# Releasing the row buffers for the key gather behind the sort, instead of at the head of the score stage

## The diff under test

The five releases of the ring's places move from the head of `scores_vector` to the end of `sort_vector`. There they stand behind VectorE's wait for the last positions of the sort. That wait comes after the last read of `s.dst_row` by VectorE and after TensorE's last read of `s.ef`. GpSimd still waits for the sorted edges to be written and for the first part of the source numbers before it gathers.

```diff
@@ sort_vector
         place_edges(IT - 1, j)
     dve.wait_ge(s.pos_ready, G)
     dve.sem_inc(s.pos_ready, 1)
+    dve.sem_inc(m.rows_free.sem, J)
@@ scores_vector
     dve.sem_inc(s.edges_free, J)
     dve.sem_inc(s.q_read, 4)
     dve.sem_inc(s.terms_read, 2)
-    dve.sem_inc(m.rows_free.sem, J)
     dve.sem_inc(s.begun, 1)
```

## The program it belongs to

```python
xn = _layernorm(h, ln1_g, ln1_b)
q = (xn @ Wq + bq).reshape(n, H, DH)
k = (xn @ Wk + bk).reshape(n, H, DH)
v = (xn @ Wv + bv).reshape(n, H, DH)
ep = ef @ We + be
scores = jnp.einsum('ehd,ehd->eh', q[dst], k[src] + ep[:, None, :]) * scale
scores = scores * ew[:, None]
m = jax.ops.segment_max(scores, dst, num_segments=n)
ex = jnp.exp(scores - m[dst])
s = jax.ops.segment_sum(ex, dst, num_segments=n)
attn = ex / s[dst]
out = jax.ops.segment_sum(attn[:, :, None] * v[src], dst, num_segments=n)
```

## The kernel as it stood

| | before |
|---|---|
| time, median of 3 runs | 5407.18 us (5405.95 to 5412.4) |
| time of the profiled execution | 5407.09 us |
| its span | 5405.2 us |
| busy share of the span: PE / DVE / POOL / ACT | 68% / 66% / 55% / 43% |
| key gathers on POOL (L522), first and last start | 901.0 and 1449.9 us |

### One profiled run, no edit

The page is one execution under the profiler, slowest core; times in us unless marked ns, Lnnn a source line. Parts: engine busy times, 40 slices in busy tenths (PEclk is TensorE's granted clock), DMA queues, the critical chain, the costliest instruction groups (busy, mean ns, idle before and its releaser), DMA issues.

```text
span 5405.2 us, 82202 instructions
## 1 busy us (share of the span) xinstructions
PE 3649.8 (68%) x20638; PEld 3323.9 (61%) x20638; DVE 3560.5 (66%) x8189; ACT 2317.7 (43%) x5545; POOL 2978.0 (55%) x3142
## 2 busy tenths in 40 slices
PE   5798862666526565950788834578885888758887
PEld 3798761545415554740777724477874887758786
DVE  3865542777786555126688847478884788848887
ACT  3011112444324332541666620466654666456664
POOL 0177774777737773000777700177763777547773
PEclk9555556888758777985677766777776777767777
DMA  3233217777513332003666520266653666445663
GB/s 101 74 96 89 85 49 121 227 224 225 159 38 105 105 105 76 0 6 80 151 147 149 143 50 1 58 149 148 145 131 88 145 149 146 100 122 145 148 146 87
DMA packets 716945, 609.76 MB, mean 113 GB/s; under 512 B 471192, under 2 KB 611851, under 8 KB 715760
## 3 DMA queue, kind: packets, MB, share of 16 engines
q0 software_dynamic: 140800, 357.94, 24.4%
q1 hardware_dynamic: 575841, 248.42, 19.5%
HBM read 563.62 MB, written 42.34 MB: 112 GB/s over the span
## 4 chain that ended last, share of the span: by engine, by line
POOL 26%; PE 25%; DVE 17%; issue 15%; ACT 9%; DMA 3%; SPq 2%; DVEq 2%; ACTq 0%; POOLq 0%; PEldq 0%
POOL sb_rows L522 14%; PE bank_low L1994 11%; POOL sorted_edges L487 8%; DVE sb_sums L2093 5%; ACT sb_sel L1926 4%; PE bank_low L1264 3%; POOL sb_rows L1879 3%; PE bank_high L1978 2%; ACT sb_sel L1929 2%; PE bank_high L1535 2%; ACT sb_sums L1937 1%; PE bank_low L1546 1%; PE bank_high L1994 1%; POOL sb_h L1879 1%; PE bank_high L1264 1%
## 5 line engine op out<-in xcount | busy, mean ns | idle before, releaser
L1879 POOL DMA_INDIRECT sb_rows<-row_table,sb_src_i x1120 | 1058.9, 945 | 1371.9 <-DMA dst_table<-sb_w 1031.8
L1978 PE MATMUL bank_high<-sb_sums 128*128 128x4 f32 x3520 | 548.0, 282 | 246.9 <-DMA sb_sums<-dst_table 244.8
L1879 POOL DMA_INDIRECT sb_h<-row_table,sb_src_i x640 | 605.4, 946 | 195.1 <-issue 188.7
L1978 PEld LDWEIGHTS bank_high<-sb_sums 128*128 128x128 f32 x3520 | 529.4, 233 | 254.3 <-issue 230.4
L2093 DVE TENSOR_TENSOR sb_sums<-sb_sums,bank_low 128x256 f32 x1320 | 555.1, 421 | 190.5 <-PE bank_low L1994 73.5
L1994 PE MATMUL bank_low<-sb_sel,sb_rows 128*128 128x128 f32 x3360 | 600.5, 356 | 98.4 <-ACT sb_sel L1929 73.6
L1994 PEld LDWEIGHTS bank_low<-sb_sel,sb_rows 128*128 128x128 f32 x3360 | 574.2, 267 | 101.7 <-ACT sb_sel L1929 70.4
L1926 ACT ACTIVATE sb_sel<-sb_w 128x128 f32<-128x128 f32 x1760 | 555.3, 386 | 0.0
L522 POOL DMA_INDIRECT sb_rows<-v_table,sb_src_i x440 | 434.4, 987 | 213.0 <-issue 132.8
L522 POOL DMA_INDIRECT sb_rows<-k_table,sb_src_i x440 | 416.1, 946 | 193.9 <-issue 131.0
L487 POOL DMA_INDIRECT sorted_edges<-sb_sums x440 | 447.2, 1016 | 126.5 <-issue 117.2
(11 more groups left out here) (403 smaller groups left out, 7486.8 us busy)
## 6 DMA issues: line engine op xcount, KB each, us to landing
sb_sums<-q_table SPq DMA_DIRECT2D x440, 128.0 KB
sb_sums<-loc_rows SPq DMA_DIRECT2D x440, 128.0 KB
sb_rows<-in_dst_row SPq DMA_DIRECT2D x55, 512.0 KB, 3.8
sb_sums<-dst_table SPq DMA_DIRECT2D x1760, 2.0 KB
sb_edge<-run_flags SPq DMA_DIRECT2D x272, 84.0 KB
sb_rows<-row_table,sb_src_i POOLq DMA_INDIRECT x1120
sb_rows<-in_efT SPq DMA_DIRECT2D x55, 260.0 KB
row_table<-sb_h SPq DMA_DIRECT2D x4, 2843.8 KB
```

Of the source, the lines that this page charges most:

```text
L1879: pool.indirect_dma_start(out=ring_rows(m, t, 1)[:, 0, :], out_offset=None, in_=m.row_table[:, :], in_offset=bass.IndirectOffsetOnAxis(ap= ...
L1978: last = pe.matmul(f.reached[:, g * KF + k - CHUNKS[c][0], :], f.turned[:, g % 3, k, :], f.window[:, g % J, k, :], start=True, stop=True)
```

## Measured

Change in run time: -0.45%.

The kernel after the change takes 5383.51 us (median of 6 runs, 5379.82 to 5385.1); the kernel before, in 6 runs, 5406.57 us. The ratio is 0.9955, with a 95% interval of 0.9942 to 0.9968: 23 us less. The profiled execution took 5383.51 us, its span is 5381.7 us against 5405.2.

A forecast was written before the change was run, and what follows sets the result against it. The prediction took GpSimd's gather to bound the score stage at 10 us per group. The sixth group's 33 us gain less 7 us for DMA sharing gave 26 us, so 5381 us, within 5368 to 5395.

The forecast's parts named there:

- the gather bounds the stage: Score stage: GpSimd's gather sets the pace, 1.25 us per issue, 10 us per group; VectorE waits about 2 us per group.
- the time won is not the 55 us by which the gather starts earlier: Ring's 40 gathers run from about 847 to 897; not all 54 us are won, as the sixth group needs the first release.
- the first group ends on the query rows once its keys are there: VectorE's first group: query-row products end at 914.83, some 3.4 us follow, so the release falls near 918, not 922.
- What the gather costs the loads beside it: DMA sharing stretches field loads by some 9 us at most and flag stores a little; 7 us taken for both.
- The bound of 9 us: Field loads: the remaining 29 us stretch by 0.36/1.19 of them, some 9 us at most.
- the small field loads might suffer far more: Loads twice as long push the head 35 us or more, about 5410 us; chances 0.06 within 0.2%, 0.03 slower.
- 33 us expected without contention: Score stage: the sixth group's gathers begin at 918 instead of 951, a gain of 33 us before DMA sharing.

## Afterwards

### Why the prediction was right, and which term was too small

The change takes 23 us off (5383.51 against 5406.57 us, ratio 0.9955 with an interval of 0.9942 to 0.9968). The main cause: the score stage goes at the pace of GpSimd's gather, 10 us per group of eight tiles. The ring of row buffers holds five groups, so the sixth group's gathers are the first that need a place given back, and they start at 927.48 us instead of 951.07. The last key gather starts 23.6 us earlier too, and all that follows takes as long as before (3955.4 and 3955.3 us).

- **That the gather bounds the stage** was right. Once VectorE has caught up, near 1030 us, it waits some 2 us per group for keys again, as in the kernel before.
- **That the time won is not the 55 us by which the gather starts earlier** was right. It now starts at 845.75 instead of 901.01 us, but the ring is full after five groups, and GpSimd then waits 31.29 us for the first of them to be given back. With three of the five places released early the kernel took 5385.41 us, about as good as all five: the last two groups' gathers nearly fit into that wait, and the ring was full 2.2 us behind the first release (928.28 and 926.04 us). With two it took 5395.23 us: the ring was full only at 936.83 us, nearly 11 us behind the first release. So the sixth group starts at the later of two times, and a place released earlier than these need brings nothing.
- **That the first group ends on the query rows once its keys are there** was right, and put 1.3 us too long: 18 us from the head (the start of the score stage) to the first release were forecast, 16.7 were measured (910.01 to 926.70), against 21.9 before. The forecast took the query rows' timing from the kernel before, where gathers ran beside their loads. After the change GpSimd stands still there, and the first product with query rows starts 7.9 us behind the head instead of 9.4. In the three variants where gathers do run there (two or three places released early, or the gather held back until all fields are loaded) it starts 9.1 to 9.7 us behind the head, and the release comes 18.1 to 19.6 us behind it.
- **What the gather costs the loads beside it** was the mis-sized term. The head waits for the field loads and the flags made from them. Its slip was put at 7 us, on the view that the loads would stretch by at most some 9 us and the gather might give way instead. The slip is 11.2 us: 10.4 in the loads (39.85 us from the first part to the last instead of 29.45) and 0.8 in the flags stage. The gather did not give way, its issues kept their 1.25 us. With the gather held back until all fields were loaded, the loads took 29.44 us again, so it is the gather that stretched them. The bound of 9 us charged the gather's DMA share, 0.36/1.19, against the old length of the loads, the time of some 23 gathers; but the gathers go on while the loads stretch, and 31 of them started before the last fields were in. At that price, which makes 1.25 x 0.36/1.19 = 0.38 us for each gather, 31 of them make 11.7 us, an estimate; measured were 10.4 us, or 0.34 each, and 0.37 each where only 16 or 24 ran beside the loads (5.9 and 8.95 us). The price is no more than a rule of thumb, as the shares do not simply add up: beside each other the gathers' packets took 0.54 and the fields' 0.71, not 0.36 and 1.19.
- **That the small field loads might suffer far more**, taking twice as long and pushing the head by 35 us, was the forecast's way to no gain. It did not come: they took 1.35 times as long.

Together: 33 us expected without contention, less 7, gave 26 us; the trace shows 22.4 us from the first part of the source numbers to the sixth group (105.28 us became 82.85). The head's larger slip takes 4.2 us more, the earlier release behind the head gives 1.3 back, and the 0.8 us from the release to the next gather, which the sum left out, takes the rest. The forecast of 5381 us stands within 3 us of the measured 5383.51; that it is so close is in part luck, as these errors partly cancel.

The Trainium skill, page DMA: Bandwidth & Descriptors, section Issuing engines are not separate DMA queues, says that transfers started by different engines run on the same 16 DMA engines and interleave. The traces agree: loads issued by SyncE lost 10.4 us to gathers issued by GpSimd.

What stays open: why the gathers' packets take a larger share beside the field loads than alone is not shown. A start of the gather between the two that were run, so that the ring fills just as the first group is given back, was not tried. Started beside the loads the gather waits 31 us for the first release; started behind them it fills the ring 4.5 us after that release, which comes at 921.01 us, and the kernel took 5384.62 us.

### What to carry to other kernels

Prefetching into a ring wins only until the first place is given back: compare the time at which the ring is full with the time of the first release, and only the later of the two moves the end. Before starting a transfer early, look at the DMA share of what it will run beside. Here the share stood at 1.27 with the field loads alone and rose no further, and each gather made the loads 0.34 to 0.37 us longer; count the transfers that will run beside the stretched loads, not beside the old ones. When the producer bounds the stage, each microsecond by which its first refill of the ring starts earlier reaches the end of the stage, as long as the consumer is faster per group, here 7.75 against 10 us.

### What the runs showed of the hardware

- Loads of 16-byte fields keep the DMA engines as busy as far larger transfers do: a share of 1.19 at 27 GB/s, beside 1.01 at 291 GB/s in the first 50 us of the score stage of the kernel before. A gather of 128 rows of 1 KB beside them cost them 5.9 us for 16 gathers, 8.95 us for 24 and 10.4 us for 31, so 0.34 to 0.37 us each, while the gather's issues kept their pace of 1.25 us.
- The gathers' packets took a DMA share of 0.36 alone (885 to 896 us of the kernel after) and of 0.54 beside the field loads, at the same pace of issue.
- With the gather beside the stores of the flags, the stretch from the last fields to the head took 29.07 us; in the four traces without a gather beside these stores it took 24.6 to 25.5 us.
